# Centering node rows with a matmul on TensorE from a feature-major input, and the residual product in four 64x64 corners of the array

## What was changed

The host lays out a second copy of x with the features on partitions: two rows of a node group beside each other, 64 features each. The first stage loads this copy alone. TensorE multiplies each 128x128 block of it with a matrix that holds the identity less 1/64 in its two diagonal blocks, so that centered rows come out node-major in PSUM (two tiles of two banks). ScalarE squares from there, and VectorE scales from there. The Newton steps run for each step of nodes, no longer for two. The residual product uses the 64x64 weights in four quarters of the array: row halves hold the two nodes of a block, column halves the two blocks of columns. The three loops of the stage are staggered anew. The later stages are unchanged.

```diff
@@ -363,7 +364,7 @@
             def load_x(s):
                 A_ctr.done(sp, s - XS)
                 p = nodes_of(s)
-                sp.dma_start(xt[s % XS][0:p, :], dense_rows(x, s)).then_inc(A_x.of(s), 16)
+                sp.dma_start(blocks(xt[s % XS][:, :], p), blocks(xT[s], p)).then_inc(A_x.of(s), 16)
 
             sp.dma_start(edge_idx[:, :, :], t["edge_idx"][:, 0:2, :]).then_inc(s_idx, 16)
             load_x(0)
...
@@ -654,6 +655,9 @@
 
             V.memset(bias16[:, :, :, :], 0.0)
             V.memset(stat[:, :, :], 1.0)
+            for h in range(2):
+                V.memset(less_mean[h * D:(h + 1) * D, h * D:(h + 1) * D], -1.0 / D)
+                V.memset(less_mean[h * D:(h + 1) * D, (1 - h) * D:(2 - h) * D], 0.0)
             V.memset(shift[:, :], -SHIFT).then_inc(s_m, 1)
 
             def setup_weights():
...
@@ -719,30 +723,23 @@
 
 
             dve.wait_ge(s_m, 1)
-
-            def center(s):
-                p = nodes_of(s)
-                dve.wait_ge(A_x.of(s), A_x.after(s))
+            dve.wait_ge(s_c, 2)
+            V.tensor_tensor(less_mean[:, :], less_mean[:, :], ident[:, :], ALU.add).then_inc(s_m, 1)
+
+            def node_h(s):
+                p = nodes_of(s)
+                c0 = (s % 2) * R
+                sum_squares(dstat(1, s, p), sq[s % 2][0:p, :], A_sq, s, A_ss)
+                invert(s, p, c0, c0 + R, A_inv, A_ss, s)
                 A_t.done(dve, s - CS)
-                A_sq.done(dve, s - 2)
-                subtract_mean(xc[s % CS][0:p, :], xt[s % XS][0:p, :], dstat(0, s, p), A_ctr, s, 1)
-
-            for i in range(PAIRS):
-                pair = [s for s in (2 * i, 2 * i + 1) if is_step(s)]
-                for s in pair:
-                    center(s)
-                if i == 4:
+                relu_scale(rows(xc[s % CS][0:p, :]), rows(W[2 + s % 2][0:p, :]), dstat(3, s, p), A_h)
+
+            for s in range(S):
+                node_h(s)
+                if s == 4:
+                    setup_weights()
+                if s == 8:
                     setup_same()
-                for s in pair:
-                    p = nodes_of(s)
-                    sum_squares(dstat(1, s, p), sq[s % 2][0:p, :], A_sq, s, A_ss)
-                invert(i, nodes_of(pair[-1]), 0, R * len(pair), A_inv, A_ss, pair[-1])
-                for s in pair:
-                    p = nodes_of(s)
-                    t_ = rows(xc[s % CS][0:p, :])
-                    relu_scale(t_, t_, dstat(3, s, p), A_h)
-                if i == 2:
-                    setup_weights()
 
 
             def edge_center(n):
...
@@ -1015,30 +1012,27 @@
 
             act.wait_ge(s_w, 16)
 
-            def square(s, ready, summed, st):
+            def square(s, centered, ready, summed, st):
                 p = nodes_of(s)
                 ready.done(act, s)
                 summed.done(act, s - 2)
-                A.activation(sq[s % 2][0:p, :], xc[s % CS][0:p, :], ACT.Square).then_inc(st.sem, 1)
-
-            def copy_hT(s, ready, taken, st):
-                p = nodes_of(s)
-                for b in range(2):
-                    c = slice(b * HALF, (b + 1) * HALF)
-                    ready.part(act, s, b + 1)
-                    taken.part(act, s - 1, b + 1)
-                    src_bank = W[0] if st is A_ht else W[1]
-                    A.activation(blocks(hT[:, c], p), blocks(src_bank[:, c], p), ACT.Copy).then_inc(st.sem, 1)
-
-            def relu_r(s):
-                p = nodes_of(s)
+                A.activation(sq[s % 2][0:p, :], centered[0:p, :], ACT.Square).then_inc(st.sem, 1)
+
+            def copy_hT(s, b):
+                p = nodes_of(s)
+                c = slice(b * HALF, (b + 1) * HALF)
+                A_t.part(act, s, b + 1)
+                A_r.done(act, s - 1)
+                A.activation(blocks(hT[:, c], p), blocks(W[0][:, c], p), ACT.Copy).then_inc(A_ht.sem, 1)
+
+            def relu_r(s, b):
+                p = nodes_of(s)
+                c = slice(b * HALF, (b + 1) * HALF)
                 A_st.done(act, s - 2)
                 A_rsq.done(act, s - 2)
-                for b in range(2):
-                    c = slice(b * HALF, (b + 1) * HALF)
-                    act.wait_ge(A_r.sem, A_r.after(s, b + 1))
-                    A.activation(blocks(rT[s % 2][:, c], p), blocks(W[1][:, c], p), ACT.Relu, bias=bres2[:, :],
-                                 accum_out=rsum[:, 2 * s + b:2 * s + b + 1]).then_inc(A_relu.sem, 1)
+                act.wait_ge(A_r.sem, A_r.after(s, b + 1))
+                A.activation(blocks(rT[s % 2][:, c], p), blocks(W[1][:, c], p), ACT.Relu, bias=bres2[:, :],
+                             accum_out=rsum[:, 2 * s + b:2 * s + b + 1]).then_inc(A_relu.sem, 1)
 
             def square_r(s):
                 p = nodes_of(s)
@@ -1047,23 +1041,19 @@
...
                 A.activation(blocks(r_junk[:, :], p), blocks(rT[s % 2][:, :], p), ACT.Square,
                              accum_out=rsq[:, s:s + 1]).then_inc(A_rsq.sem, 1)
 
-            for i in range(PAIRS + 1):
-                a, b = 2 * i, 2 * i + 1
-                if is_step(a - 2):
-                    copy_hT(a - 2, A_t, A_r, A_ht)
-                if is_step(a):
-                    square(a, A_ctr, A_ss, A_sq)
-                if is_step(a - 2):
-                    relu_r(a - 2)
-                if is_step(b):
-                    square(b, A_ctr, A_ss, A_sq)
-                if is_step(a - 1):
-                    copy_hT(a - 1, A_t, A_r, A_ht)
-                if is_step(a - 2):
-                    square_r(a - 2)
-                if is_step(a - 1):
-                    relu_r(a - 1)
-                    square_r(a - 1)
+            for s in range(-1, S + 2):
+                if is_step(s - 1):
+                    copy_hT(s - 1, 0)
+                if is_step(s - 2):
+                    relu_r(s - 2, 1)
+                if is_step(s - 1):
+                    copy_hT(s - 1, 1)
+                if is_step(s - 2):
+                    square_r(s - 2)
+                if is_step(s + 1):
+                    square(s + 1, W[2 + (s + 1) % 2], A_ctr, A_ss, A_sq)
+                if is_step(s - 1):
+                    relu_r(s - 1, 0)
 
 
             def edge_square(n, p, ready, summed, st):
...
         @block.tensor
         def _(pe):
             T = nc.tensor
-            pe.wait_ge(s_c, 2)
-            pe.wait_ge(s_w, 16)
+            pe.wait_ge(s_m, 2)
             b_res = bias16[:, 0, :, :].rearrange("p r d -> p (r d)")
             b_out = bias16[:, 1, :, :].rearrange("p r d -> p (r d)")
 
@@ -1266,21 +1255,43 @@
                 ins.then_inc(st.sem, 1)
 
 
+            def center(s):
+                p = nodes_of(s)
+                pe.wait_ge(A_x.of(s), A_x.after(s))
+                A_h.done(pe, s - 2)
+                for b in range(2):
+                    for i in range(4):
+                        c = (4 * b + i) * P
+                        ins = T.matmul(W[2 + s % 2][0:p, c:c + P], xt[s % XS][:, c:c + p], less_mean[:, :],
+                                       start=(i == 0), stop=(i == 3))
+                    ins.then_inc(A_ctr.sem, 1)
+
             def r_product(s, b):
-                p = nodes_of(s)
-                c = slice(b * HALF, (b + 1) * HALF)
+
+                p = nodes_of(s)
+                half = slice(b * D, (b + 1) * D)
                 pe.wait_ge(A_ht.sem, A_ht.after(s, b + 1))
-                A_relu.part(pe, s - 1, b + 1)
-                T.matmul(blocks(W[1][:, c], p), wres2[:, :], blocks(hT[:, c], p), start=True, stop=True)\
-                 .then_inc(A_r.sem, 1)
-
-            for s in range(S):
-                pe.wait_ge(A_h.sem, A_h.after(s))
-                for b in range(2):
-                    A_ht.part(pe, s - 1, b + 1)
-                    transpose_h(s, b, W[0], A_t)
-                for b in range(2):
-                    r_product(s, b)
+                A_relu.done(pe, s - 1)
+                for h in range(2):
+                    f = slice(h * D, (h + 1) * D)
+                    ins = T.matmul(blocks(W[1][half, h * HALF:(h + 1) * HALF], p), wres2[f, f],
+                                   blocks(hT[f, b * HALF:(b + 1) * HALF], p), start=True, stop=True)
+                    if b:
+                        ins.then_inc(A_r.sem, 1)
+
+            for s in range(-1, S + 1):
+                if is_step(s - 1):
+                    pe.wait_ge(A_h.sem, A_h.after(s - 1))
+                    for b in range(2):
+                        A_ht.part(pe, s - 2, b + 1)
+                        transpose_h(s - 1, b, W[0], A_t)
+                if is_step(s + 1):
+                    center(s + 1)
+                if s == 0:
+                    pe.wait_ge(s_w, 16)
+                if is_step(s - 1):
+                    for b in range(2):
+                        r_product(s - 1, b)
 
 
             pe.wait_ge(s_b, 12)
...
@@ -1591,6 +1602,18 @@
     return np.concatenate([out[name] for name, _ in PACKED], axis=1)
 
 
+def node_layout(x):
+
```

(20 more changed lines are left out.)

## The program it belongs to

```python
def _layernorm(x, axis=-1, eps=1e-05):
    m = jnp.mean(x, axis=axis, keepdims=True)
    v = jnp.var(x, axis=axis, keepdims=True)
    return (x - m) / jnp.sqrt(v + eps)
...
h = jnp.maximum(_layernorm(x, axis=-1), 0.0)
...
out = agg + jax.nn.relu(feat @ W_res + b_res)     # feat is h; agg comes from the edges
mean = jnp.mean(out, axis=0)                      # over all nodes
```

## Where the time went without the edit

| what | value |
| --- | --- |
| time, median of 3 (lowest, highest) | 2157.18 us (2154.54, 2165.82) |
| profiled execution, its own time and its span | 2144.17 us, 2142.0 us |
| mean granted TensorE clock, share of full speed | 0.788 |
| TensorE, VectorE, ScalarE, GpSimd busy in the span | 71%, 70%, 40%, 51% |
| residual product, all steps, busy | 127.7 us in 196 instructions |
| GpSimd idle until a stored group freed its ring slot (gathers into gout) | 69.6 us |

### One profiled run, no edit

One profiled execution on the slowest core, in us unless ns is written; L12 is line 12 of the kernel. 1 busy time (PEld: TensorE's weight loads), 2 busy tenths in 40 slices (PEclk: granted clock), 3 DMA queues, 4 the chain that ended last, 5 costly groups with the idle time before them and its releaser, 6 DMA issues.

```text
span 2142.0 us, 22722 instructions
## 1 busy us (share of the span) xinstructions
PE 1530.2 (71%) x6619; PEld 1022.8 (48%) x6619; DVE 1489.6 (70%) x2772; ACT 850.6 (40%) x1497; POOL 1083.3 (51%) x989
## 2 busy tenths in 40 slices
PE   4366654577776203885888988888759977999994
PEld 2133222466665103774666666666534533555551
DVE  8679995667776003866999799766536755888883
ACT  4377774222221000223666566545402322333332
POOL 7768777655557775454000000255465674443445
PEclk8678897576676555877999799766668997999997
DMA  6457656466543001323444344444433432334320
GB/s 206 150 179 230 208 191 200 163 228 218 173 135 110 28 23 49 103 83 110 151 155 164 133 160 150 144 142 152 121 103 105 152 104 66 109 122 122 123 69 15
DMA packets 139616, 286.41 MB, mean 134 GB/s; under 512 B 31154, under 2 KB 48379, under 8 KB 139496
## 3 DMA queue, kind: packets, MB, share of 16 engines
q1 hardware_dynamic: 107176, 254.36, 34.9%
q0 software_dynamic: 32320, 30.62, 6.4%
HBM read 164.51 MB, written 121.80 MB: 134 GB/s over the span
## 4 chain that ended last, share of the span: by engine, by line
PE 43%; DVE 20%; another core or an unknown queue 16%; issue 12%; ACT 4%; DMA 3%; POOL 2%; SPq 0%; DVEq 0%; ACTq 0%; POOLq 0%
PE banks L1400 7%; PE banks L1390 5%; DVE stat L697 4%; PE banks L1454 3%; DVE stat L705 3%; PE banks L1321 3%; PE banks L1477 2%; PE banks L1372 2%; PE banks L1304 2%; PE banks L1484 2%; PE banks L1475 2%; DVE xc L711 2%; PE banks L1265 2%; PE banks L1448 2%
## 5 line engine op out<-in xcount | busy, mean ns | idle before, releaser
L577 POOL DMA_INDIRECT agg_ring<-agg_rows,edge_idx x196 | 226.1, 1154 | 520.7 <-DMA edge_agg<-agg_ring 460.2
L581 POOL DMA_INDIRECT out<-agg,put_last x196 | 204.1, 1041 | 206.2 <-DVE agg L976 141.3
L577 POOL DMA_INDIRECT gout<-in_x,edge_idx x192 | 218.3, 1137 | 132.7 <-DMA edge_x<-gout 69.6
L577 POOL DMA_INDIRECT x_ring<-in_x,edge_idx x200 | 230.6, 1153 | 74.4 <-issue 62.4
L581 POOL DMA_INDIRECT agg_rows<-agg,put_first x196 | 203.0, 1036 | 116.3 <-issue 65.5
L1400 PEld LDWEIGHTS banks<-packed,cT 96*128 96x128 f32 (+1 forms) x1568 | 217.1, 220 | 49.4 <-issue 48.0
L1400 PE MATMUL banks<-packed,cT 96*128 96x64 f32 (+1 forms) x1568 | 223.4, 304 | 0.0
L1265 PE MATMUL banks<-ident,xc 128*128 128x128 f32 (+1 forms) x784 | 131.7, 316 | 90.9 <-DVE xc L711 56.6
L1274 PE MATMUL banks<-hT,packed 128*128 128x512 f32 (+1 forms) x196 | 127.7, 784 | 95.0 <-ACT hT L1031 54.8
L1390 PE MATMUL banks<-hT,packed 64*96 64x512 f32 (+1 forms) x392 | 136.4, 778 | 63.2 <-ACT cT L1131 53.5
L1265 PEld LDWEIGHTS banks<-ident,xc 128*128 128x128 f32 (+1 forms) x784 | 111.3, 165 | 142.9 <-issue 84.1
(11 more groups left out here) (153 smaller groups left out, 3206.8 us busy)
## 6 DMA issues: line engine op xcount, KB each, us to landing
xt<-in_x SPq DMA_DIRECT2D x96, 512.0 KB, 3.9
r_rows<-rT SPq DMA_DIRECT2D x48, 512.0 KB
xe<-edge_x SPq DMA_DIRECT2D x96, 256.0 KB
agg_rows<-rb SPq DMA_DIRECT2D x48, 512.0 KB
rT<-r_rows SPq DMA_DIRECT2D x48, 512.0 KB
out<-xt SPq DMA_DIRECT2D x48, 512.0 KB, 2.6
edge_r<-rr SPq DMA_DIRECT2D x48, 256.0 KB
rr<-edge_r SPq DMA_DIRECT2D x48, 256.0 KB
```

The lines of the kernel that those rows point to most:

```text
L577: A.indirect_dma_start(to, None, table[:, :], bass.IndirectOffsetOnAxis(ap=idx, axis=0), bounds_check=limit, oob_is_err=False).then_inc(si ...
L581: A.indirect_dma_start(table[:, :], bass.IndirectOffsetOnAxis(ap=idx, axis=0), rows_of, None, bounds_check=limit, oob_is_err=False).then_i ...
```

## Measured

The kernel now needs 4.6% more time.

The kernel after takes 2250.1 us (median; 2210.76 to 2271.71), the kernel before 2155.86 us. The ratio is 1.046, with a 95% interval of 1.033 to 1.058: slower, outside the predicted range. It is taken from the executions that did not fall in a slower state, so it is not quite the quotient of the medians.

A forecast was written before the change was run, and what follows sets the result against it. VectorE was taken to bound the first stage at 6.03 us a step; 49 x (6.03 - 5.6) = 21 us, plus a few from the start, about 28 us saved, gave 2128 us, between 2080 and 2172.

The forecast's parts named there:

- the predicted range: Whole kernel: 2128 us, between 2080 and 2172 us; faster 0.68, the same 0.18, slower 0.14.
- VectorE bounded the stage before: First stage before: VectorE works through nearly all of 12.06 us a pair of node steps, busy 292.65 of 348 us.
- the change takes the mean and the subtraction from it: VectorE, first stage: loses 1.21 + 1.23 us a step, gains 2.5 us a pair, then needs about 4.8 us a step.
- the pace, 5.6 us for each step of nodes after the change: First stage after the change: 5.6 us a node step instead of 6.03 us, over 49 steps.
- Eight centering products: TensorE, each node step: eight added products of 128 columns, estimated at 2.3 to 3.5 us more.
- the corner product: TensorE, first stage: should cost no more than before, since row halves overlap.
- The terms given for TensorE: First stage: 3.7 us a step before, 2.3 to 3.5 us more for centering, put at 5.2 to 6.5 us.
- The 10.5 us of the loop for two steps: First stage: from one scaled step over transposes, copies, square, sum and Newton steps to the step after next, about 10.5 us.
- the 28 us that were predicted: First stage saving: 21 us from the pace and a few more from the start, about 28 us in all.
- a change in the length of the stage reaches the end of the kernel: After the first stage: the edge stage and the chain of gathers and scatters move forward with it, about 28 us.
- The way to slower that was named, a low TensorE clock at 6.6 us a step: First stage: centering, transposes and product at 6.6 us take 28 us more, 2185 us; slower overall had chance 0.14.

## Looking back

### Why the prediction was wrong

The main cause: GpSimd's gathers of edge rows, which run beside the first stage, follow each other without a break in the kernel after, every 1.30 us, and in long rows of them TensorE and ScalarE hardly get instructions through. They cost the stage of the kernel after 188 us and that of the kernel before 27.9 us. The kernel before had, without meaning to, a brake on them. VectorE's subtraction and scale read two operands from SBUF, and a gather that began inside one took 1.7 to 1.9 us (once 1.5) instead of 1.0 us, 32 of 131 from 120 to 320 us. The change dropped the subtraction and let the scale read from PSUM, and after it no gather is held. The stage ends at 455.5 us instead of 346.7 us, and the whole kernel goes from 2155.86 to 2250.1 us.

What shows it: with the gathers moved behind the stage, the kernel after finishes it at 267.5 us and the kernel before at 318.8 us. With short memsets on GpSimd between the gathers and nothing else changed, it ends at 318.7 us and the kernel takes 2067.81 us, 0.981 of the kernel before. With the row sums and deviations of the kernel before in PSUM, so that its VectorE reads one SBUF operand, its stage ends at 389.7 us and it takes 1.021 of its time.

- That VectorE bounded the stage before, and that the change takes the mean and the subtraction from it (2 x 2.44 us a pair of steps) for a second run of the Newton steps (2.5 us a pair), was right. VectorE's busy time in the stage fell from 292.65 to 221.37 us.
- The step that failed was the pace, 5.6 us for each step of nodes after the change. It added up the work of VectorE, ScalarE and TensorE and one loop between them, took for granted that the stage would run at what these need, and put what the gathers beside it cost at nothing. Where GpSimd waits, the pace is even better, 4.68 us. But the stage averages 455.5 / 49 = 9.3 us, because of GpSimd, which the sum did not hold. The profile before had hints: gathers of 1.73 and 1.92 us among many of 1.00 us, and the stretch from 690 to 840 us, shown below.
- The terms were too high. Eight centering products take 1.95 us at the full clock (granted 1.00 from 22.4 to 24.5 us), where 2.3 to 3.5 us were estimated, and the corner product 1.09 us a step. The terms given for TensorE, 3.7 us and 2.3 to 3.5 us, add up to 6.0 to 7.2 us a step and not to the 5.2 to 6.5 us that were stated; without gathers it is busy 200.74 / 49 = 4.1 us. The 10.5 us of the loop for two steps came without a working; two steps take 9.4 us at the free pace. Without gathers the change saves 318.8 - 267.5 = 51.3 us, against the 28 us that were predicted. That the stage with pauses between the gathers ends just 28.0 us before that of the kernel before (318.7 against 346.7 us) is luck, since the gathers still slow it there.
- That a change in the length of the stage reaches the end of the kernel was right, with the other sign: the stage ends 109 us later, the last gather and the last scatter start 118 us later, and the span is 103 us longer.
- The way to slower that was named, a low TensorE clock at 6.6 us a step, was not the cause. The mean granted clock of the stage is 0.78 with the gathers, 0.92 with pauses between them and 0.95 without them, on the same instructions of TensorE: it follows the starving.

The missing brake by itself explains part of the loss. The kernel before loses 43 us when it is taken away (346.7 to 389.7 us), the kernel after 109 us, although its loop is the shorter one without gathers. The other 66 us fall on the new loop under the same unbroken gathers. That TensorE has 32 instructions a step to bring through in place of 12 is the likely reason; it was only argued. An operation of 1.22 us added to VectorE's loop in the kernel after ended the stage at 392.9 us when it read two SBUF operands and at 415.8 us when it read one and held no gather, against 455.5 and 460.1 us without it. So a slower loop seems to help by itself, but these are single profiles, the totals overlap, and how much it counts stays open.

### What to carry to other kernels

An engine that is off the critical path can set the pace of all others by how it issues. Before VectorE work beside a row of indirect transfers is removed, look whether single gathers are longer than the rest, and what they met. When a loop becomes tighter, give GpSimd's gathers a pace of their own, as the 1.07 us of memsets after every four gathers did here: they brought the kernel after from 1.046 to 0.981 of the kernel before, each ratio from a session of its own (medians of 2250.1 and 2067.81 us). Only this one length and spacing of pauses was run.

### What the runs showed of the hardware

Gathers of 128 rows of 256 bytes each at 1.30 us, without a break, hold up TensorE and ScalarE, though the transfers are far from full: from 46 to 76 us of the kernel after, where the hold is worst, the DMA share is 0.12. TensorE then starts one instruction every 0.6 to 2.8 us where it otherwise needs 1.95 us for sixteen. The hold does not begin with the row: in the one that starts at 108.28 us sixteen take 1.95 us at 118.86 us, and those from 124.13 us on come in ones, twos and threes. The kernel before has at most five gathers of 1.0 us between two long ones from 127 to 311 us, and the kernel with pauses rows of four. How long a row may be was not measured. On VectorE no such hold is seen: its Newton steps in a row follow each other every 0.21 us, as from 165.25 to 166.93 us, and later in the row it waits for ScalarE. The kernel before shows the like in its edge stage, where the scatters run so. Its window from 690 to 840 us (columns: stretch, length, busy us of TensorE, its weight loads, VectorE, ScalarE and GpSimd, granted clock, DMA share, GB/s) has 107 scatters, TensorE busy for 21 us and a DMA share of 0.12:

```profile
690.00:840.00 150.00, 20.89 (x75) 17.10 (x75) 17.24 (x40) 5.42 (x12) 105.35 (x107) 0.51 0.12 36
```

The worst stretch of the kernel after, in the same columns:

```profile
46.00:76.00 30.00, 6.48 (x20) 4.58 (x18) 0.00 (x0) 0.86 (x1) 19.91 (x20) 0.56 0.12 23
```

What inside the chip holds the engines is not shown by any run. For TensorE it is not a semaphore, since products without a wait are late.

A VectorE operation of 128x1024 with two SBUF operands holds a gather of GpSimd that begins inside it until the operation is over: the gather ends 0.85 to 0.88 us after the operation, early or late as it began (all 84 lengthened gathers of three kernels from 120 to 320 us: the kernel before, and the kernel after with the added operation in two places). One that began before the operation takes 1.0 us as ever. With the row sums and deviations of the kernel before in PSUM, or with the added operation reading one operand from there, no gather is lengthened (0 of 117 and 0 of 110). Length alone is no sign of it: the first eight gathers of the kernel after, from 4.46 us on, take 1.6 to 1.8 us without such an operation, for a reason that no run shows. The Trainium skill, "SBUF — State Buffer", section "Who interferes with whom", says that a VectorE instruction with two SBUF inputs contends with a GpSimd instruction that reads SBUF, and one with a single SBUF input, outside its 2-port modes, does not. The trace agrees, by these counts.
